# Attention over four positions by pairs of tiles with its norms on ScalarE, and causal attention with its units in another order

### What does this kernel compute?

```python
def _layernorm(x, axis=-1, eps=1e-05):
    m = jnp.mean(x, axis=axis, keepdims=True)
    v = jnp.var(x, axis=axis, keepdims=True)
    return (x - m) / jnp.sqrt(v + eps)
...
x = x + _L0_ffn_ref(_layernorm(x, axis=-1), ...)
x = x + _L1_attn_ref(_layernorm(x, axis=-1), L1_attn_weight_qkv, L1_attn_weight_proj)
x = x + _L1_xattn_ref(_layernorm(x, axis=-1), ctx_2048, ctx_2048)
x = x + _L1_ffn_ref(_layernorm(x, axis=-1), ...)

def _L1_attn_ref(x, weight_qkv, weight_proj):
    seq, batch, hidden = x.shape        # 4, 512, 512; 16 query heads, 4 key heads, head of 32
    qkv = x.reshape(-1, hidden) @ weight_qkv.T
    ...
    scores = jnp.einsum('bhqd,bhkd->bhqk', q, k) * scale
    scores = jnp.where(causal, scores, jnp.float32(-jnp.inf))
    probs = jax.nn.softmax(scores, axis=-1)
    attn = jnp.einsum('bhqk,bhkd->bhqd', probs, v)
    ...
    return (attn @ weight_proj.T).reshape(seq, batch, hidden)

def _L1_xattn_ref(query, key, value):   # causal over 512 keys, 16 heads of 32
    ...
```

### What does the change do?

In `phase_d` the work goes by pairs of tiles. ScalarE takes the mean, the centred tile and the variance by activations with an accumulated sum; the root is applied by ScalarE when it evacuates the projection. The softmax and shares are computed for both tiles of a pair at once, with the position that the shorter tile lacks masked. The output projection is one pass in fp32, with no split of its operands. Three buffers instead of two take the gathered rows. The moments of the next norm are computed by ScalarE in this stage, their roots by GpSimd. In `phase_e` the norm's statistics are gone from the start, the tiles of a batch go in the pairs (0, 3) and (1, 2), and the units alternate between the two tiles of a pair; buffers grow to fit.

```diff
-        wo_hi = sb("d_wo_hi", [P, EC, E], F32R)
-        wo_lo = sb("d_wo_lo", [P, EC, E], F32R)
-        xn = sb("d_xn", [P, 2, E])
+        wo = sb("d_wo", [P, EC, E])
...
         qkv = sb("d_qkv", [P, NT, KVH, GD])
-        prod = sb("d_prod", [P, SQ, E])
-        score = sb("d_score", [P, SQ, H])
-        top = sb("d_top", [P, H])
-        prob = sb("d_prob", [P, SQ, H])
-        total = sb("d_total", [P, H])
+        prod = sb("d_prod", [P, 2, SQ, E])
+        score = [sb(f"d_score{n}", [P, 2, 2 * n + 2, H]) for n in range(2)]
+        top = sb("d_top", [P, 2, H])
+        diff = sb("d_diff", [P, 2, SQ, H])
...
-        picked = sb("d_picked", [P, 2, TOPK, E])
+        at = sb("d_at", [P, 2, EC, P])
+        picked = sb("d_picked", [P, RING, TOPK, E])
...
-        def pipelined(eng, front, back, tail, steps=None, per=0):
-
-
-            def group(c, ahead):
-                for s in range(SQ):
-                    back(c, s, ahead)
-                tail(c, SQ - 1)
-
-            for s in range(SQ):
-                front(0, s)
-            with eng.Fori(0, TPB - 1) as c:
-                if steps:
-                    steps.enter(c, per)
-                group(c, True)
-                if steps:
...
-                def finish_norm(n):
-                    t = tile_at(n)
...
-
-                for n in range(NT):
-                    if n >= 2:
-                        pool.wait_ge(combined, n - 1)
+                def gather(n):
+                    if n >= RING:
+                        pool.wait_ge(combined, n - RING + 1)
                     for k in range(TOPK):
                         nc.gpsimd.indirect_dma_start(
-                            out=picked[:, n % 2, k], out_offset=None, in_=routing.y_slots,
-                            in_offset=bass.IndirectOffsetOnAxis(ap=routing.slot[:, tile_at(n), k:k + 1], axis=0)).then_inc(picked_done[n % 2], 16)
-                    if n > 0:
-                        finish_norm(n - 1)
-                finish_norm(NT - 1)
+                            out=picked[:, n % RING, k], out_offset=None, in_=routing.y_slots,
+                            in_offset=bass.IndirectOffsetOnAxis(ap=routing.slot[:, tile_at(n), k:k + 1], axis=0)).then_inc(picked_done[n % RING], 16)
+
+                def root(n):
+                    t = tile_at(n)
+                    pool.wait_ge(var_done, n + 1)
+                    nc.gpsimd.tensor_scalar(core.rstd[:, t:t + 1], var[:, t:t + 1], LN_EPS, None, ALU.add).then_inc(shifted_var, 1)
+                    pool.wait_ge(shifted_var, n + 1)
+                    nc.gpsimd.tensor_tensor(core.rstd[:, t:t + 1], core.rstd[:, t:t + 1], core.neg_half[:, 0:1], ALU.pow).then_inc(rstd_ready, 1)
+
...
+                def next_root(c):
+
+                    pool.wait_ge(e_var_done, SQ * (c + 1))
+                    nc.gpsimd.tensor_scalar(core.rstd[:, c:NT:TPB], e_var[:, c:NT:TPB], D / E, D * LN_EPS, ALU.mult, ALU.add).then_inc(e_shifted, 1)
+                    pool.wait_ge(e_shifted, c + 1)
+                    nc.gpsimd.tensor_tensor(core.rstd[:, c:NT:TPB], core.rstd[:, c:NT:TPB], core.neg_half[:, 0:SQ], ALU.pow).then_inc(e_ready, 1)
+
+                for n in range(2):
+                    nc.gpsimd.memset(score[n][:, 0, 2 * n + 1], MASKED).then_inc(masked, 1)
...
+                        next_root(n // 4 - 2)
+                next_root(2)
+                next_root(3)
+                pool.wait_ge(e_ready, TPB)
 
...
+                def center(n):
+                    t = tile_at(n)
+                    act.wait_ge(combined, n + 1)
+                    if n >= 2:
+                        act.wait_ge(xt_ps, n - 1)
+                        act.wait_ge(var_done, n - 1)
+                    nc.scalar.activation(xc[:, n % 2], core.x[:, t], ACT.Identity, scale=-1.0 / E, accum_out=neg_mean[:, t:t + 1]).then_inc(mean_done, 1)
+                    act.wait_ge(mean_done, n + 1)
+                    nc.scalar.activation(xc[:, n % 2], core.x[:, t], ACT.Identity, bias=neg_mean[:, t:t + 1]).then_inc(xc_done, 1)
+
...
+                def variance(n):
+                    t = tile_at(n)
+                    act.wait_ge(xc_done, n + 1)
+                    if n > 0:
+                        act.wait_ge(var_done, n)
+                    nc.scalar.activation(square[:, 0], xc[:, n % 2], ACT.Square, scale=E ** -0.5, accum_out=var[:, t:t + 1]).then_inc(var_done, 1)
...
+                def take_qkv(n):
+                    t = tile_at(n)
+                    act.wait_ge(rstd_ready, n + 1)
                     act.wait_ge(qkv_ps, n + 1)
                     for half in range(2):
-                        ins = nc.scalar.copy(qkv[:, ds(n), 2 * half:2 * half + 2, :],
-                                             bank[2 + 2 * (s % 2) + half][:, 0:HALF].rearrange("p (g n) -> p g n", g=2))
-                        ins.then_inc(qkv_done, 1)
-
...
-                def front(c, s):
-                    xt(c, s)
-                    evacuate(c, s)
-
-                def back(c, s, ahead):
-                    n = c * SQ + s
-                    if s > 0:
-                        tail(c, s - 1)
-                    if ahead:
-                        xt(c + 1, s)
-                    act.wait_ge(shifted, n + 1)
-                    nc.scalar.activation(prob[:, 0:s + 1], score[:, 0:s + 1], ACT.Exp, scale=D ** -0.5).then_inc(exp_done, 1)
-                    if ahead:
-                        evacuate(c + 1, s)
-
-                def tail(c, s):
-                    act.wait_ge(at_ps, c * SQ + s + 1)
-                    nc.scalar.copy(at_hi[:, s % 2], bank[6][:].rearrange("p (c n) -> p c n", c=EC)).then_inc(at_hi_done, 1)
-
-                pipelined(act, front, back, tail)
+                        nc.scalar.activation(qkv[:, n, 2 * half:2 * half + 2, :], bank[2 + half][:, 0:HALF].rearrange("p (g n) -> p g n", g=2),
+                                             ACT.Identity, scale=core.rstd[:, t:t + 1]).then_inc(qkv_done, 1)
...
+                def exponentials(p):
+                    m = p % 2 * 2 + 2
+                    act.wait_ge(shifted, p + 1)
+                    nc.scalar.activation(prob[:, :, 0:m], diff[:, :, 0:m], ACT.Exp, scale=D ** -0.5).then_inc(exp_done, 1)
+
...
+                def next_stats(n):
+
+                    t = tile_at(n)
+                    act.wait_ge(x_done, n + 1)
+                    if n > 0:
+                        act.wait_ge(e_var_done, n)
+                    nc.scalar.activation(square[:, 1], core.x[:, t], ACT.Identity, scale=1.0 / E, accum_out=core.moments[:, t, 0:1]).then_inc(e_mean_done, 1)
+                    act.wait_ge(e_mean_done, n + 1)
+                    nc.scalar.activation(square[:, 1], core.x[:, t], ACT.Square, scale=-1.0, bias=core.moments[:, t, 0:1],
+                                         accum_out=e_var[:, t:t + 1]).then_inc(e_var_done, 1)
+
+                act.wait_ge(loaded[0], 16)
...
+                for p in range(PAIRS):
+                    a = 2 * p
+                    if p > 0:
+                        take_at(a - 1)
+                    if a + 3 < NT:
+                        center(a + 3)
+                    if p > 0:
+                        next_stats(a - 2)
+                    if a + 3 < NT:
+                        variance(a + 3)
+                    if a + 2 < NT:
+                        take_qkv(a + 2)
+                    if a + 3 < NT:
+                        take_xt(a + 3)
+                    exponentials(p)
+                    if p > 0:
+                        next_stats(a - 1)
+                    if a + 4 < NT:
+                        center(a + 4)
+                        variance(a + 4)
+                    if a + 3 < NT:
+                        take_qkv(a + 3)
+                    take_at(a)
+                    if a + 4 < NT:
+                        take_xt(a + 4)
+                take_at(NT - 1)
...
-                        cols = slice(HALF * half, HALF * (half + 1))
                         for e in range(EC):
-                            last = matmul3(nc, bank[2 + 2 * (s % 2) + half][:, 0:HALF], xt_hi[:, s % 2, e], xt_lo[:, s % 2, e],
-                                           wq_hi[:, e, cols], wq_lo[:, e, cols], start=e == 0, stop=e == EC - 1)
+                            cols = slice(HALF * half, HALF * (half + 1))
+                            last = matmul3(nc, bank[2 + half][:, 0:HALF], xt_hi[:, n % 2, e], xt_lo[:, n % 2, e], wq_hi[:, e, cols], wq_lo[:, e, cols],
+                                           start=e == 0, stop=e == EC - 1)
...
+                def output(n):
                     pe.wait_ge(at_done, n + 1)
-                    pe.wait_ge(x_done, n + 1)
+                    if n == 0:
+                        pe.wait_ge(loaded[1], 16)
+                    if n >= 2:
+                        pe.wait_ge(x_done, n - 1)
                     for e in range(EC):
```

(219 more changed lines are left out.)

284 lines of the change are left out of this document (133 added, 151 removed).

### Where does the old version spend its time?

How to read it: one execution, slowest core, us unless ns; L and a number is a source line. 1 busy time by engine, 2 the same in 40 slices (tenths; PEclk the granted TensorE clock), 3 DMA queues, 4 the chain that set the end, 5 groups by cost and what they waited for, 6 DMA issues and landing times. The chain is left out here.

```text
span 2127.7 us, 34501 instructions
## 1 busy us (share of the span) xinstructions
PE 1742.8 (82%) x11180; PEld 1447.8 (68%) x11180; DVE 1326.3 (62%) x2507; ACT 711.6 (33%) x1807; POOL 1061.0 (50%) x1003
## 2 busy tenths in 40 slices
PE   5999994868949999999994465566999999489895
PEld 4777773647948999999994455544666676377773
DVE  6565667774215565656564698874666665567775
ACT  3333447531102333232322111112556455344331
POOL 4555664306769998889302754302332421465540
PEclk9999997979979999999997788775899987799997
DMA  8951002014556777677444543202000000200000
GB/s 287 393 209 36 21 26 76 9 50 171 208 175 207 254 237 238 224 237 236 155 133 161 148 119 89 59 0 81 2 2 2 1 2 1 100 1 21 16 20 25
DMA packets 105792, 235.62 MB, mean 111 GB/s; under 512 B 12848, under 2 KB 17584, under 8 KB 105520
## 3 DMA queue, kind: packets, MB, share of 16 engines
q1 hardware_dynamic: 72400, 132.50, 18.0%
q0 software_dynamic: 28160, 92.30, 13.8%
q10 hardware_dynamic: 5088, 8.84, 1.1%
HBM read 133.46 MB, written 100.14 MB: 110 GB/s over the span
## 5 line engine op out<-in xcount | busy, mean ns | idle before, releaser
L1607 PE MATMUL bank<-r_up_hi,r_xt_hi 128*128 x508 | 182.2, 359 | 10.2 <-POOL r_down_lo L1543 10.2
L1793 POOL DMA_INDIRECT d_picked<-y_slots,c_slot_i x96 | 104.9, 1093 | 139.7 <-POOLq L109 112.3
L1609 PE MATMUL bank<-r_up_lo,r_xt_hi 128*128 x508 | 171.4, 337 | 0.0
L1608 PE MATMUL bank<-r_up_hi,r_xt_lo 128*128 x508 | 171.1, 337 | 0.0
L2179 ACT ACTIVATE e_prob<-bank,e_neg_top 128x128 f32<-128x128 f32 (+3 forms) x256 | 132.2, 523 | 104.8 <-DVE e_neg_top L2333 95.6
L2333 DVE TENSOR_REDUCE e_neg_top<-bank 128x2 f32<-128x256 f32 (+3 forms) x128 | 104.6, 823 | 88.6 <-PE bank L2241 87.7
L1674 DVE TENSOR_TENSOR r_ht_lo<-bank,r_ht 128x128 fp32r<-128x128 f32 x127 | 37.1, 292 | 163.6 <-ACT r_ht L1566 163.6
L1118 POOL DMA_INDIRECT x_slots<-c_xn,c_slot_i x96 | 94.1, 980 | 82.5 <-DVE c_slot_i L1364 53.6
L2251 PE MATMUL bank<-ident,e_prob 128*128 128x128 f32 x640 | 116.3, 307 | 16.7 <-DVEq L2324 7.4
L1540 POOL TENSOR_TENSOR r_up_lo<-r_up_raw,r_up_hi 128x1536 fp32r<-128x1536 f32 x32 | 111.9, 3498 | 0.0
L1566 ACT CAST r_ht<-bank 128x256 fp32r<-128x256 f32 x127 | 47.3, 373 | 180.3 <-PE bank L1617 180.3
(11 more groups left out here) (397 smaller groups left out, 5502.0 us busy)
## 6 DMA issues: line engine op xcount, KB each, us to landing
r_rows<-x_slots SPq DMA_DIRECT2D x127, 256.0 KB, 3.3
y_slots<-r_y SPq DMA_DIRECT2D x127, 256.0 KB, 2.3
x_slots<-c_zeros SPq DMA_DIRECT2D x15, 2048.0 KB, 19.0
r_up_raw<-in_wg_all_dram POOLq DMA_DIRECT2D x32, 384.0 KB, 4.3
r_up_raw<-in_wu_all_dram POOLq DMA_DIRECT2D x32, 384.0 KB, 4.9
r_down_raw<-in_wd_all_dram POOLq DMA_DIRECT2D x32, 256.0 KB, 5.3
r_down_raw<-in_wd_all_dram POOLq DMA_DIRECT2D x64, 128.0 KB, 5.9
rounded_context<-a_w_raw ACTq DMA_DIRECT2D x16, 256.0 KB, 2.0
```

Source lines behind the costliest of these rows:

```text
L1607: nc.tensor.matmul(out, xt_hi[:, u.slot(2), c], hi, start=c == 0, stop=False)
L1608: nc.tensor.matmul(out, xt_lo[:, u.slot(2), c], hi, start=False, stop=False)
L1609: last = nc.tensor.matmul(out, xt_hi[:, u.slot(2), c], up_lo[:, k, c, :].rearrange("p a n -> p (a n)"), start=False, stop=c == EC - 1)
L1793: nc.gpsimd.indirect_dma_start(out=picked[:, n % 2, k], out_offset=None, in_=routing.y_slots, in_offset=bass.IndirectOffsetOnAxis(ap=routi ...
```

### What were the times without the change?

| | before |
|---|---|
| median of 3 runs | 2126.79 us (2124.15 to 2131.55) |
| profiled execution | 2129.47 us, span 2127.7 us |
| TensorE busy | 1742.8 us (82%) |
| VectorE busy | 1326.3 us (62%) |
| ScalarE busy | 711.6 us (33%) |
| GpSimd busy | 1061.0 us (50%) |
| mean granted TensorE clock | 0.89 |

### Faster or slower?

The kernel now needs 3.6% less time.

The kernel after took 2050.39 us (median of 4 runs, 2043.39 to 2058.96); the kernel before took 2127.78 us beside it. The ratio is 0.964, with a 95% interval of 0.959 to 0.968: 77 us less. The profiled execution of the kernel after took 2054.51 us, its span is 2052.5 us and its mean granted TensorE clock 0.915 (before 0.890).

The account below looks back on a forecast made before the run. The prediction took VectorE to set the pace in the attention over four positions and TensorE to bound the causal attention. 2126.8 - 38 - 10 - 2 gave about 2077 us, range 2050 to 2103.

Parts of the forecast that it names:

- the attention over four positions: First stage, paced by VectorE: about 50 us of its work leave, 10 to 15 return as waits, leaving 38 us gain.
- the causal attention: Second stage, bound by TensorE: alternating light and heavy units fills only its gaps, about 26 us, of which 10 count.
- the norm's earlier start: The norm's start moves from the causal attention into the stage before: a gain of 2 us at most.
- VectorE's load in the first stage: Attention over four positions: statistics, split and normalization (40.6 us) plus about 10 us more leave VectorE, about 50 us.
- What comes back as waits: Attention over four positions: next tiles' products queue behind both output products; 10 to 15 us of the 50 return.
- The strongest way to the other side: Each of 8 pairs waits 7 us or more extra, causal attention loses as much: 2140 us; slower: 0.04.
- The output projection in fp32 would cost TensorE less: First stage's output product: one fp32 pass of 512 columns about 1.2 us, against 1.7 us for three passes.

### Why the prediction held in its range and missed in its terms

The measured 2050.39 us lie at the very edge of the forecast range of 2050 to 2103; the forecast was 2077. That they lie inside it is luck: two of the four executions took less than 2050 us. The forecast had two main terms, 38 us for the attention over four positions and 10 for the causal attention (and 2 for the norm's earlier start). The profiles show 45.8 and 35.7. The main cause of the gain is twofold. First, VectorE lost 48.8 us of work in the stage that it bounds: with 23.6 us of statistics put back on it, that stage got 16.6 us longer. Second, pairing light with heavy tiles in the causal attention kept TensorE's clock at full from its first rise to the end of its work there: with the units in the order of the tiles again, and nothing else changed, the kernel took 27 us more.

**VectorE's load in the first stage: right.** The prediction put about 50 us of VectorE's work off the path, by the rows of the statistics, the split and the normalization. Measured: busy 243.9 us before, 195.0 after.

**What comes back as waits: the new wait was right, but old ones went away.** The prediction let 10 to 15 us of the 50 return, since in pairs with one or two positions VectorE has too little work to cover TensorE's queue. VectorE's idle time in the stage went up by only 3.1 us, from 69.1 to 72.2. These are its longest waits in the attention over four positions in the kernel before, then in the changed one (line that waited, releaser: us in total, times, longest).

```profile
DVE x_sb L1939 <- PE bank L73: 20.5, 9, 5.6
DVE d_wq_lo L1904 <- ACT d_wq_hi L1804: 14.5, 1, 14.5
DVE x_sb L1911 <- DMA d_picked<-y_slots,c_slot_i: 11.7, 3, 6.1
DVE d_at_lo L1933 <- ACT d_at_hi L1836: 6.6, 5, 1.9
DVE d_xt_lo L1928 <- ACT d_xt_hi L1809: 5.4, 1, 5.4
```

```profile
DVE x_sb L1987 <- DMA d_picked<-y_slots,c_slot_i: 24.8, 2, 16.7
DVE d_xt_lo L1996 <- ACT d_xt_hi L1845: 20.4, 8, 7.5
DVE x_sb L2040 <- PE bank L1957: 12.5, 3, 5.5
```

The wait that the prediction named is there: ahead of the split of the transposed tile it grew from 5.4 us to 20.4 in 8 places, by 15.0, the upper end of the 10 to 15. At 1312 us, for one, TensorE turns the tile only behind an output product and 24 products of the tile before it, and VectorE waits 2.5 us for it. What the prediction left out is that old waits go away with the old order: the sum ahead of the residual addition fell from 20.5 to 12.5 us, the one for the attention output's high part (6.6) is gone with the split, and the wait for the rounded weight (14.5) now lies inside the wait for the first gathered rows (11.7 became 24.8). That is why this term came out at 45.8 us and not 38. How much of it is VectorE's load alone stays open: with 23.6 us of statistics put back only 16.6 us returned, at which rate 48.8 us would be worth 34 (an estimate), and the pairs and the third buffer were not taken back by themselves.

**The strongest way to the other side: it did not come.** The prediction feared that each pair of tiles would wait 7 us or more for its own round trip, and the causal attention would lose as much, for 2140 us. VectorE's idle time rose by 3.1 us over all eight pairs, and alternating the units lost nothing.

**The output projection in fp32 would cost TensorE less: wrong, with no term of the sum on it.** The prediction took four times the mean of a transpose's record, 1.2 us, against three passes of 0.57. Records of TensorE overlap, so their means are not its time; starts have to be taken. At full clock, one tile's output projection before (its first and last record; start and duration in us) and after:

```profile
1300.39 0.50 PE L71 MATMUL bank<-d_wo_hi,d_at_hi 128*128 128x512 f32 x1 [1.38 <-DVE d_at_lo L1933]
...
1303.05 0.40 PE L73 MATMUL bank<-d_wo_hi,d_at_lo 128*128 128x512 f32 x1
```

```profile
1304.77 3.70 PE L1957 MATMUL bank<-d_wo,d_at 128*128 128x512 f32 x8 [0.68 <-ACT d_at L1864]
```

Twelve fp32r passes took 3.06 us, the four fp32 products take 3.70. TensorE pays 0.6 us a tile more; the stage gains from the change of precision only in that VectorE's split of 0.69 us a tile is gone, and in this stage VectorE's time is the one that counts. The Trainium skill, page "Perfetto Trace Analysis", section "Tensor Engine Instruction (MATMUL, LD_WEIGHTS)", says that the end time of a TensorE record is estimated from the instruction's size. This case agrees: the twelve records before, 0.4 to 0.5 us each, start 0.23 us apart behind the first.

**The causal attention: the term that was mis-sized.** The prediction counted only TensorE's idle time (some 26 us) and let alternation fill 10 of it. It took the granted clock as given. TensorE's idle time fell by 6.1 us, and the order alone was worth 9.7 us of it (with the order of the tiles put back it grew by that much), so this part was right. But its busy time on the same matmuls fell by 29.6 us. In the kernel before, the clock fell to half three times, each time behind the first and lightest tile of a batch, for 68 us in all, 48 of them at the last one. One of these falls by single microseconds (stretch: length, busy PE with its records, PEld, DVE, ACT, POOL; granted clock, DMA share, GB/s):

```profile
1570.00:1571.00 1.00, 1.00 (x12) 0.91 (x12) 0.88 (x2) 0.00 (x0) 0.95 (x1) 1.00 0.06 16
1571.00:1572.00 1.00, 0.58 (x11) 0.16 (x8) 1.00 (x3) 0.77 (x5) 1.00 (x2) 1.00 0.00 0
1572.00:1573.00 1.00, 0.82 (x8) 0.71 (x8) 0.06 (x1) 0.73 (x5) 1.00 (x1) 1.00 0.00 0
1573.00:1574.00 1.00, 1.00 (x9) 0.71 (x8) 0.69 (x1) 0.00 (x0) 0.38 (x1) 0.62 0.00 0
1574.00:1575.00 1.00, 1.00 (x7) 1.00 (x6) 0.34 (x1) 0.92 (x4) 0.00 (x0) 0.50 0.00 0
```

TensorE is busy again when the clock falls (the last column but two), and the same engine share of 1.00 then holds 7 to 9 records instead of 12. The prediction rested on the busy share of one stretch of 50 us, 1600 to 1650, in which the clock was 1.00 throughout. The stretches beside it show the falls in the granted clock, and TensorE still busier:

```profile
1550.00:1600.00 50.00, 47.54 (x492) 34.88 (x480) 33.38 (x53) 25.15 (x94) 17.47 (x14) 0.90 0.01 2
...
1750.00:1800.00 50.00, 48.71 (x353) 34.45 (x353) 26.11 (x37) 22.58 (x68) 7.28 (x6) 0.65 0.00 1
```

In the changed kernel TensorE stood still for a little longer than in this fall (0.66 us against 0.60), and the clock stayed:

```profile
1561.00:1562.00 1.00, 0.34 (x4) 0.20 (x3) 0.86 (x2) 0.81 (x3) 0.30 (x1) 1.00 0.00 0
1562.00:1563.00 1.00, 1.00 (x11) 0.70 (x9) 0.92 (x2) 0.48 (x1) 0.98 (x1) 1.00 0.00 0
```

Two kernels that differ from the changed one in the order alone show what keeps the clock. With the tiles one after the other the clock fell three times (24 us at half) and first rose 10 us later, TensorE's busy time grew by 14.8 us and its idle time by 9.7, and the stage took 353.2 us instead of 328.7. With units alternating between tiles 0 and 1, then 2 and 3, it also fell three times (37 us at half), and the stage took 349.9 us. So it is not the alternation; it is that the light tile goes with the heaviest and the two middle ones together. Each of these stages was profiled once, but the whole kernels took 2070 to 2088 and 2075 to 2080 us in four executions each, against 2043 to 2059. With the new causal attention alone behind the old first stage, the clock did not fall and the kernel took 25 us less than the kernel before. This gain thus doesn't need the new first stage.

The remaining 11.2 us between the old causal attention (364.4 us) and the new one in the order of the tiles (353.2) are 14.8 us less busy time, from 68 and 24 us at half clock, against 3.6 us more idle time. Both have the same order; whether the deeper buffers or chance made the falls shorter was not tried and stays open. So does what brings the clock down. Most falls came in or right behind the light tiles, but not all, and not behind every light tile; 128 more products of 128x128 in the light units did not hold the clock up, they made the stage 20.1 us longer, and the clock fell five times.

**The norm's earlier start: wrong in sign, by the trace.** The prediction gave it 2 us at most. In the changed kernel the last root is GpSimd's last work, and behind it GpSimd's queue drains for 7.9 us before the barrier can come, with nothing else running. In the kernel before the same drain took 8.8 us and had ended 70 us before the stage's end. With the roots moved behind the barrier the drain was hidden again and the two stages took 7.5 us less together in the profiles, while the root itself lay under the 7 us behind the barrier that TensorE waits for the context's load anyway. The kernel's median fell by 3.5 us, to 2046.87, which its spread doesn't resolve.

### What carries over to other kernels?

Where TensorE bounds a stage, read its granted clock in every stretch, and by single microseconds where it dips, not only its busy share: pairing light with heavy units was worth more here by the clock than by the waits it filled (14.8 and 9.7 us). Where another engine bounds, sum its rows that go, and look for the old waits that go with the old order. Give the engine with the longest drain (here GpSimd, 8 us) its last work early in the stage, and compare matmuls by their starts, not by the means of their records.

### What did the runs show of the hardware?

- TensorE's granted clock in the causal attention stood at 1.00 (2.4 GHz) or at 0.50 (1.2 GHz) in all microseconds but those of a switch. Behind its first rise it fell for 3 to 48 us at a time, with TensorE 0.94 to 1.00 busy while it was low; in the kernels with the new order it fell for 3 us or not at all. The Trainium skill, page "TensorE: Matmul & The Clock Gate", section "What's actually happening", states these two levels and no others; the trace agrees. Its section "A second HAM failure mode: psum-queue depth-cycling" tells of a kernel whose clock swings because TensorE idles briefly between groups of matmuls. In the kernel before, each of the three falls came within about 1 us of the end of a wait of 0.6 us, which agrees; but the changed kernel had eleven microseconds at 0.59 busy or less behind the first rise, down to 0.32, and no fall behind them.
- After a still stretch of TensorE the clock rose late: 39.5 us after the start of the causal attention in the changed kernel, 42.7 in the kernel before, and 26.4 to 56.7 in the others. The shortest and the 42.7 have the same old stage and the same 9 us of standstill ahead; what sets it stays open.
- GpSimd's drain at the end of a block took 7.9 to 10.1 us in the three stages in which GpSimd issues DMAs of its own, and 1.4 to 2.5 us in the four others. In the changed kernel it took 7.9 us though the last of these DMAs had been issued 67 us before it (1343.2 and 1410.1 us). That it is a cost of these DMAs was not tried by itself.
- One fp32 product of 128x512 took 0.89 us from start to start (3.70 us less the last record's 0.59, over 7 records, times two), three fp32r passes 0.70 us (three times 0.23), both at full clock.
